# Two attention ends reordered, the first attention's loop written out, a unit's transposes put together

## The diff under test

In a unit of the first attention, the three groups of transposes stand together at its start, in three PSUM banks, ahead of the second Wo product of the unit behind (`i - 1`), which had ended that unit; the Q projection's first half follows. On DVE the low part of Q now comes before the maxima of score blocks 0 and 1; maxima and exponentials of blocks 2 and 3 move into the next unit. The three iterations of the loop over `g` are written out on every engine. At the end of both attentions the order is new: layer norm is split into sums, variance and norm, the norm itself moves from DVE to ACT (with a bias computed on POOL), and the first two gate and up products of the FFN are made in halves (`pe_gu_half`, 256 columns each) that start with the first batch that is normed, between the attention's last products. The last two output products of the second attention go behind the FFN's first step.

```diff
-        pT_bank, wo_bank = [bank_t[0], bank_t[1], bank_t[0]], [bank_b, bank_t[2]]
+        pT_bank, pT_tail_bank, wo_bank = (bank_o, bank_t[0], bank_t[1]), bank_t, (bank_b, bank_t[2])
...
         def pe_unit0(pe, g, i, last):
-            if not (last and i >= TAIL):
-                pe_pT(pe, g, i, 0, last)
-                pe_pT(pe, g, i, 1, last)
-                pe_q(pe, g, i + QLEAD, 0)
-            pe_pT(pe, g, i, 2, last)
+            for step in range(3):
+                pe_pT(pe, g, i, step, last)
+            if g or i:
+                pe_wo(pe, g, i - 1, 1)
+            pe_q(pe, g, i + QLEAD, 0)
             pe_pv(pe, g, i, last)
             pe_q(pe, g, i + QLEAD, 1)
+            if not last:
+                pe_jobs0(pe, g, i)
             pe_scores(pe, g, i + 2, 0)
             pe_scores(pe, g, i + 2, 1)
             pe_wo(pe, g, i, 0)
             pe_scores(pe, g, i + 2, 2)
             pe_scores(pe, g, i + 2, 3)
...
-            pe_wo(pe, g, i, 1)
...
         def ve_unit0(ve, g, i, last):
-            ve_pT(ve, g, i, 0, last)
-            ve_pT(ve, g, i, 1, last)
+            ve_max(ve, g, i + 1, 2)
+            ve_max(ve, g, i + 1, 3)
...
+            for step in range(3):
+                ve_pT(ve, g, i, step, last)
+            if g or i:
+                ve_add0(ve, g, i - 1, 1, 0)
+                ve_add0(ve, g, i - 1, 1, 1)
             ve_gain(ve, g, i)
-            ve_pT(ve, g, i, 2, last)
             ve_o(ve, g, i, last)
+            ve_q(ve, g, i + QLEAD)
             ve_max(ve, g, i + 2, 0)
             ve_max(ve, g, i + 2, 1)
-            ve_q(ve, g, i + QLEAD)
...
             ve_add0(ve, g, i, 0, 0)
             ve_add0(ve, g, i, 0, 1)
-            ve_max(ve, g, i + 2, 2)
-            ve_max(ve, g, i + 2, 3)
...
-            with pe.Fori(0, KV0 - 1) as g:
+            for g in range(KV0 - 1):
                 for i in range(UNITS0):
                     pe_unit0(pe, g, i, False)
...
         def pe_tail0_ffn(pe, g):
+            pe.wait_ge(l_hi, NT + 2)
+            pe_gu_half(pe, 0, 0, 0, 0, NT + 2)
             pe_wo(pe, g, 15, 0)
+            pe_gu_half(pe, 0, 1, 1, 0, NT + 2)
+            pe_ln(pe, 1, 1, ln1_banks[1])
             pe_wo(pe, g, 15, 1)
+            pe.wait_ge(l_hi, NT + 4)
+            pe_gu_half(pe, 0, 0, 0, SEQ, NT + 4)
+            pe_gu_half(pe, 0, 1, 1, SEQ, NT + 4)
...
+        def pe_gu_half(pe, n, m, ms, c0, lo_done):
...
+            for w, bank, _ in both:
+                for c in range(KC):
+                    for k, name in enumerate(w_hi):
+                        pe.matmul(bank[:, cols], t[name][:, ms % 2, w, c, :], xT_hi[:, c, cols],
+                                  start=c == 0 and k == 0, stop=False)
+                if w == 0:
+                    pe.wait_ge(l_lo, lo_done)
+            for w, bank, done in both:
+                for c in range(KC):
+                    mm = pe.matmul(bank[:, cols], t["gu_hi"][:, ms % 2, w, c, :], xT_lo[:, c, cols],
+                                   start=False, stop=c == KC - 1)
...
+        def pe_tail1_ffn(pe, jj):
+            pe.wait_ge(b_add, 2 * BATCH * KV1 - 1)
+            pe_ln(pe, 3, 0, ln3_banks[0])
+            pe_p1T(pe, jj, 6, True)
+            pe_o1(pe, jj, 6, 0)
+            pe.wait_ge(l_hi, 3 * NT + 2)
+            pe_gu_half(pe, 1, 0, 0, 0, 3 * NT + 2)
+            pe_o1(pe, jj, 6, 1)
+            pe.wait_ge(b_add, 2 * BATCH * KV1)
+            pe_gu_half(pe, 1, 1, 1, 0, 3 * NT + 2)
+            pe_ln(pe, 3, 1, ln3_banks[1])
+            pe_p1T(pe, jj, 7, True)
+            pe.wait_ge(l_hi, 3 * NT + 4)
+            pe_gu_half(pe, 1, 0, 0, SEQ, 3 * NT + 4)
+            pe_gu_half(pe, 1, 1, 1, SEQ, 3 * NT + 4)
+
+        def pe_tail1_last(pe, jj):
+            for c in range(TB):
+                pe_o1(pe, jj, 7, c, p1T_odd)
...
-            ve_o(ve, g, 14, True)
-            ve_ln_norm(ve, 1, 0)
...
+            ac_ln_norm(ac, 1, 0, 1)
             ac_o(ac, g, 14, True)
```

More of the change, by code:

```diff
@@ L406, in po_ln, with po_ln_bias, ac_ln_norm @@
                              ALU.pow).then_inc(l_rstd, 1)
+        def po_ln_bias(po, k, b, nmean_done):
+            po.wait_ge(l_var, BATCH * k + b + 1)
+            po.tensor_tensor(ln_bias[:, 2 * b:2 * b + 2], ln_mv[:, 2 * b:2 * b + 2, 0], neg_one[:, 0:2],
+                             ALU.mult).then_inc(l_nmean, 1)
+            po_ln(po, k, b)
+            po.wait_ge(l_nmean, nmean_done)
+            po.wait_ge(l_rstd, BATCH * k + b + 1)
+            po.tensor_tensor(ln_bias[:, 2 * b:2 * b + 2], ln_bias[:, 2 * b:2 * b + 2], ln_rstd[:, 2 * b:2 * b + 2],
+                             ALU.mult).then_inc(l_bias, 1)
+        def ac_ln_norm(ac, k, b, bias_done):
+            ac.wait_ge(l_bias, bias_done)
+            if b > 0:
+                ac.wait_ge(l_xn, NT * k + 2 * b)
+            for t in (2 * b, 2 * b + 1):
+                ac.activation(ln_out[:, t % 4, :], x_sb[:, t, :], ACT.Identity, bias=ln_bias[:, t:t + 1],
+                              scale=ln_rstd[:, t:t + 1]).then_inc(l_xn, 1)
         def ve_ln_norm(ve, k, b):
@@ L502, in pT_bank_of @@
         def pT_bank_of(i, step, last):
-            if last and i >= TAIL and step == 2:
-                return bank_a if i < 14 else bank_o
+            if last and i >= TAIL:
+                return pT_tail_bank[step] if step < 2 else bank_a if i < 14 else bank_o
             return pT_bank[step]
@@ L520, in pe_pT @@
                 pe.wait_ge(a_dup, per_g(UNITS0, g) + i + 1)
[L521 to L534, removed]
+            if step == 1 and i - 1 in VT_JOBS and not last:
+                pe.wait_ge(a_vTc, per_g(3, g) + 3 + VT_JOBS.index(i - 1) + 1)
+            if i - 1 in K_JOBS and not last and step > 0 and pT_bank[step] is job_bank_of(i - 1):
+                pe.wait_ge(a_klo, per_g(3, g) + 3 + K_JOBS.index(i - 1) + 1)
+            if i - 1 in V_JOBS and not last and step > 0 and pT_bank[step] is v_bank_of(i - 1):
+                pe.wait_ge(a_vlo, per_g(BATCH, g) + BATCH + V_JOBS.index(i - 1) + 1)
+            if i == 0 and step > 0:
+                pe.wait_ge(a_vlo, per_g(BATCH, g) + BATCH)
+            if step == 2 and last and i >= TAIL:
+                pe.wait_ge(a_qlo, KV0 * UNITS0)
             for j in range(4):
@@ L592, in pe_v, with pe_jobs0 @@
             mm.then_inc(a_v, 1)
-        def pe_unit0(pe, g, i, last):
-            if not (last and i >= TAIL):
-                pe_pT(pe, g, i, 0, last)
-                pe_pT(pe, g, i, 1, last)
-                pe_q(pe, g, i + QLEAD, 0)
-            pe_pT(pe, g, i, 2, last)
+        def pe_jobs0(pe, g, i):
+            if i == VT_JOBS[0]:
+                pe.wait_ge(a_wkv_lo, g + 2)
+            if i in VT_JOBS:
+                pe_vT(pe, job_bank, KV_ORDER[VT_JOBS.index(i)])
+            if i in K_JOBS and i != K_CTX_UNIT:
+                pe_k(pe, job_bank, K_LOOP[K_JOBS.index(i)])
+            if i in V_JOBS:
+                if i == V_JOBS[0]:
+                    pe.wait_ge(a_vTc, per_g(3, g) + 6)
+                pe_v(pe, v_bank_of(i), V_JOBS.index(i))
+        def pe_unit0(pe, g, i, last):
+            for step in range(3):
[3 more added lines that the diff above has]
+            pe_q(pe, g, i + QLEAD, 0)
             pe_pv(pe, g, i, last)
             pe_q(pe, g, i + QLEAD, 1)
+            if not last:
+                pe_jobs0(pe, g, i)
             pe_scores(pe, g, i + 2, 0)
@@ L607, in pe_unit0 @@
             pe_scores(pe, g, i + 2, 3)
[L608 to L621, removed]
-            pe_wo(pe, g, i, 1)
+            if i == K_CTX_UNIT and not last:
+                pe_k(pe, job_bank_of(i), 2)
         def pe_tail0(pe, g):
+            for step in range(3):
+                pe_pT(pe, g, TAIL, step, True)
+            pe_wo(pe, g, TAIL - 1, 1)
             for i in (12, 13):
@@ L637, in pe_tail0 @@
             pe_pv(pe, g, 14, True)
-            pe_pT(pe, g, 15, 0, True)
+            for step in range(3):
+                pe_pT(pe, g, 15, step, True)
             pe_wo(pe, g, 14, 0)
             pe.wait_ge(a_exp, 4 * KV0 * UNITS0 + 2)
[L641 to L645, removed]
+            pe.wait_ge(a_tlo, 3 * KV0 * UNITS0 - 2)
+            pe_ln(pe, 1, 0, ln1_banks[0])
             pe_wo(pe, g, 14, 1)
@@ L779, in ac_unit0 @@
             p = i // 4
[L780 to L783, removed]
+            if i - 1 == K_CTX_UNIT and not last:
+                ac_exp(ac, g, i + 1, 2)
+                ac_exp(ac, g, i + 1, 3)
+                ac_k(ac, g + 1, K_JOBS.index(i - 1), job_bank_of(i - 1), 2)
+            for step in range(3):
+                ac_pT(ac, g, i, step, last)
+            if not (i - 1 == K_CTX_UNIT and not last):
+                ac_exp(ac, g, i + 1, 2)
+                ac_exp(ac, g, i + 1, 3)
             if i % 4 == 1 and not (last and p + 1 >= PAIRS0):
@@ L793, in ac_unit0 @@
             ac_q(ac, g, i + QLEAD)
[L794 to L798, removed]
             if not last:
@@ L801, in ac_unit0 @@
```

(223 more changed lines are left out.)

88 lines of the change are left out of this document (52 added, 36 removed).

## The program it belongs to

```python
x = x + tanh(g_xattn[0]) * xattn0(layernorm(x), ctx)    # 32 heads, 4 kv heads, keys = 64 context + 256 latents
x = x + tanh(g_ffn[0])   * ffn0(layernorm(x))           # 512 -> 1376 -> 512
x = x + tanh(g_xattn[1]) * xattn1(layernorm(x), ctx, mask)  # 32 heads, 8 kv heads, 64 context keys, q and k normed
x = x + tanh(g_ffn[1])   * ffn1(layernorm(x))           # 512 -> 1792 -> 512
# attention: q = y @ Wq; softmax(q k^T * scale (+ mask)) v, then @ Wo
# ffn: (silu(y @ Wg^T) * (y @ Wu^T)) @ Wd^T
```

## Where the time went without the edit

| what | value |
|---|---|
| time, median of 3 runs | 1586.78 us |
| the profiled execution's own time / its span | 1584.82 us / 1583.0 us |
| PE, DVE, ACT, POOL busy, share of the span | 97%, 66%, 51%, 33% |
| PE busy, 80 to 200 us (units of the first attention) | 120.00 of 120.00 us |
| PE busy, 720 to 800 us (end of the first attention) | 72.28 of 80.00 us, granted clock 0.96 |
| PE busy, 770 to 775 us | 3.42 of 5.00 us, granted clock 0.52 |
| PE busy, 1350 to 1400 us (into the end of the second attention) | 44.86 of 50.00 us, granted clock 0.98 |
| PE busy, 1400 to 1405 us | 4.08 of 5.00 us, granted clock 0.50 |

### One profiled run, no edit

The page is one execution under the profiler, slowest core; times in us unless marked ns, Lnnn a source line. Parts: engine busy times, 40 slices in busy tenths (PEclk is TensorE's granted clock), DMA queues, the critical chain, the costliest instruction groups (busy, mean ns, idle before and its releaser), DMA issues.

```text
span 1583.0 us, 24806 instructions
## 1 busy us (share of the span) xinstructions
PE 1530.9 (97%) x8472; PEld 1310.2 (83%) x8472; DVE 1052.2 (66%) x2286; ACT 802.1 (51%) x1602; POOL 514.6 (33%) x373
## 2 busy tenths in 40 slices
PE   6999999999999999999899999999999999979998
PEld 5788887888788888888688787899999999957887
DVE  5677667776677676877741525888888888864232
ACT  4455455554455545555343334656666666535443
POOL 3111111111112111111244445667766776530000
PEclk9999999999999999999999999999999999989999
DMA  6000100000000000000022334011111211002222
GB/s 195 1 28 28 41 28 16 28 32 23 30 27 28 14 15 27 28 21 14 27 89 91 97 99 137 28 55 54 53 40 40 66 40 28 11 14 70 70 70 87
DMA packets 102492, 74.60 MB, mean 47 GB/s; under 512 B 33904, under 2 KB 89200, under 8 KB 102384
## 3 DMA queue, kind: packets, MB, share of 16 engines
q1 hardware_dynamic: 102384, 73.23, 15.6%
HBM read 71.12 MB, written 2.10 MB: 46 GB/s over the span
## 4 chain that ended last, share of the span: by engine, by line
PE 66%; issue 22%; DVE 6%; POOL 5%; ACT 1%; DMA 0%; SPq 0%; POOLq 0%; DVEq 0%; ACTq 0%
PE bank_a L453 14%; PE bank_s L453 11%; PE bank_t L1374 6%; PE bank_b L453 5%; PE bank_t L1087 5%; PE bank_s L1332 3%; PE bank_s L495 3%; PE bank_b L563 3%; PE bank_t L1363 2%; PE bank_t L563 2%; PE bank_t L536 2%; PE bank_t L453 2%; PE bank_b L1087 2%; POOL wq_lo L986 1%; POOL wo_lo L986 1%
## 5 line engine op out<-in xcount | busy, mean ns | idle before, releaser
L1005 POOL TENSOR_TENSOR prob<-prob,ones 128x256 f32<-128x256 f32 x64 | 39.2, 613 | 618.0 <-ACT prob L726 618.0
L726 ACT ACTIVATE prob<-bank_s,nmax 128x320 f32<-128x320 f32 x256 | 132.7, 523 | 131.1 <-DVE nmax L854 131.1
L453 PE MATMUL bank_a<-xT_hi,wq_hi 128*128 128x512 f32 (+1 forms) x512 | 179.6, 351 | 1.1 <-DVE qT_lo L864 1.1
L453 PE MATMUL bank_a<-xT_lo,wq_hi 128*128 128x512 f32 (+1 forms) x512 | 173.6, 339 | 0.0
L453 PE MATMUL bank_a<-xT_hi,wq_lo 128*128 128x512 f32 (+1 forms) x512 | 173.2, 338 | 0.0
L772 ACT ACTIVATE pT_hi<-bank_t 128x512 fp32r<-128x512 f32 x188 | 106.0, 597 | 106.1 <-PE bank_t L536 101.2
L854 DVE TENSOR_REDUCE nmax<-bank_s 128x1 f32<-128x320 f32 x256 | 115.7, 486 | 32.2 <-PE bank_s L495 32.2
L453 PE MATMUL bank_s<-xT_lo,gu_hi 128*128 128x512 f32 x300 | 118.7, 396 | 0.0
L453 PE MATMUL bank_s<-xT_hi,gu_hi 128*128 128x512 f32 x300 | 118.7, 396 | 0.0
L882 DVE SCALAR_TENSOR_TENSOR x_sb<-bank_b,gain,x_sb 128x512 f32<-128x512 f32 x128 | 95.2, 743 | 24.5 <-PE bank_b L563 24.4
L536 PEld LDWEIGHTS bank_t<-ident,prob 128*128 128x128 f32 x752 | 89.8, 141 | 24.8 <-issue 6.8
(11 more groups left out here) (279 smaller groups left out, 4618.8 us busy)
## 6 DMA issues: line engine op xcount, KB each, us to landing
stage<-in_wq SPq DMA_DIRECT2D x16, 512.0 KB, 3.7
stage<-in_wo SPq DMA_DIRECT2D x16, 512.0 KB, 3.7
stage<-in_wq1T SPq DMA_DIRECT2D x16, 512.0 KB, 3.6
stage<-in_wo1T SPq DMA_DIRECT2D x16, 512.0 KB, 3.7
stage<-in_wg0T SPq DMA_DIRECT2D x22, 256.0 KB, 3.0
stage<-in_wu0T SPq DMA_DIRECT2D x22, 256.0 KB, 3.4
stage<-in_wd0T SPq DMA_DIRECT2D x22, 256.0 KB, 3.4
stage<-in_wg1T SPq DMA_DIRECT2D x28, 128.0 KB, 2.3
```

Of the source, the lines that this page charges most:

```text
L453: mm = pe.matmul(out_ap, a(c), b(c), start=first and c == chunks[0] and n == 0, stop=last and c == chunks[-1] and n == len(passes) - 1)
L726: ac.activation(prob[:, i % 2, j, 0:KVL0], bank_s[j % 2][:, 0:KVL0], ACT.Exp, bias=nmax[:, j:j + 1], accum_out=rsum[:, i % 2, j:j + 1]).th ...
```

## Measured

Change in run time: -0.22%.

The change takes the kernel from 1585.98 us to 1582.46 us (medians of 12 runs each): ratio 0.9978, 95% interval 0.9969 to 0.9988, so 3.5 us faster. The profiled execution after has a span of 1579.1 us against 1583.0 us.

A forecast was written before the change was run, and what follows sets the result against it. The prediction took PE, busy in 97% of the span, to bound the kernel. It summed -6.5 (loop) - 16 (ends) - 3 (transposes) + 12 (new wait) to about -13 us: 1574 us, range 1557 to 1589.

The forecast's parts named there:

- The new wait: In each plain unit of the first attention, PE stalls about 0.3 us for the late maximum; some 39 units, 12 us lost.
- The 0.8 us: On DVE in a plain unit, Q's low part goes first, so the maximum starts near 719.0, 0.8 us late.
- The slack of 0.5 us: In a plain unit before, block 0's exponential is over at 719.33 and PE needs it at 719.82, 0.5 us later.
- The count: Some 39 units of the first attention have no extra projection to hide the new stall.
- The prediction's way to slower: New stall of 0.5 us in all 60 units, 30 us, and ends giving only 10 back: 1597 us; slower had chance 0.16.
- The ends: At both attentions' ends, idle time and clock loss estimated at 10 and 17 us; FFN half products fill part, 16 us back.
- The loop: First attention's two loop turns cost 4.8 us idle and slow first matmuls after the second; written out, 6.5 us less.
- The transposes together: In the units of the first attention, putting the transposes together saves at most 0.05 us a unit, 3 us.

## Looking back

### Why the prediction had the right terms and a gain too large by ten microseconds

The prediction was 1574 us, 13 us faster; measured were 1582.46 us, 3.5 us faster. Its sum had four terms: 6.5 us back from the loop that is written out, 16 us from the two ends, 3 us from the transposes, and 12 us lost to a new wait of TensorE. All four exist. The forecast sum (-13.5 us) missed the spans (-3.9 us) by 9.6 us. The new wait was too small by 8.9 us; the loop had a second half that was not seen, 2.7 us, and gains that nobody foresaw, 2.8 us, made up for it.

**The main cause of the measured outcome** is the order on VectorE in a unit of the first attention: the low part of Q now stands ahead of the maxima of the score blocks, and TensorE waits 0.53 us for the exponential in 39 units. With that order alone put back, the kernel took 1561.28 us, 21.2 us less than the change as made; with that swap alone made in the kernel before, it took 1616.77 us, 31 us more. Everything else in the change together is worth about 24 us, and this one order takes back 21.

**The new wait: right mechanism, size 0.3 us predicted, 0.53 us measured.** This is the step that failed most: "the maximum starts near 719.0, 0.8 us late, and PE stalls about 0.3 us", worked out as 0.8 us of delay less 0.5 us of slack. The 0.8 us were right: Q's last matmul to the maximum took 718.19 - 717.32 = 0.87 us before and 694.39 - 692.72 = 1.67 us after. The slack of 0.5 us was wrong. It was read from the end of ACT's record (719.33) to PE's start (719.82). But PE needs time behind that end: after the change ACT's record ends at 695.52 and PE starts at 695.67, 0.15 us later, so only 0.34 us were slack and 0.46 us became a stall. The first score matmul behind a wait then takes 0.22 us to the next (695.67 to 695.89), where it took 0.14 us before (719.82 to 719.96): 0.08 us more, in all 0.54 us, as the 0.53 us of a unit say. The starts, first before, then after:

```profile
717.32 0.40 PE L453 MATMUL bank_a<-xT_hi,wq_lo 128*128 128x512 f32 x1
...
719.82 0.30 PE L495 MATMUL bank_s<-k_hi,qT_hi 128*128 128x320 f32 x1
719.96 0.31 PE L495 MATMUL bank_s<-k_lo,qT_hi 128*128 128x320 f32 x1
```

```profile
695.33 0.19 ACT L767 ACTIVATION_READ_ACCUMULATOR prob<-bank_s,nmax 128x1 f32 x1
...
695.67 0.38 PE L524 MATMUL bank_s<-k_hi,qT_hi 128*128 128x320 f32 x1 [0.29 <-ACT prob L767]
695.89 0.30 PE L524 MATMUL bank_s<-k_lo,qT_hi 128*128 128x320 f32 x1
```

The Trainium skill, in "Perfetto Trace Analysis", section "Summary: the profiler window per engine type", lists the propagation of a semaphore among what a profile doesn't show for DVE and ACT; the 0.15 us here agree with that. The count was right: 39 units predicted, 39 new waits seen. So 12 us became 20.9 us. The prediction's way to slower had the size of the stall, 0.5 us, but put it in all 60 units.

**The ends: right in sum.** Predicted were 16 us back of an estimated 27 us of idle time and lost clock; the trace has 8.9 us at the first end and 6.6 us at the second, 15.5 us. The split was not said, and it is uneven: nearly all of the 10 us estimated for the first end came back, and 6.6 of 17 us at the second, of which some 0.6 us are units that got shorter for another reason (below). No run separates the parts of the new order. What is left there hangs on the softmax of the last units (waits of TensorE, PE, after the change, 1327 to 1424 us):

```profile
PE bank_t L1423 <- POOL prob1n L1977: 3.3, 1, 3.3
PE bank_t L1450 <- DVE p1T_lo L1774: 2.0, 1, 2.0
PE bank_t L1439 <- DVE vw_lo L1809: 1.3, 1, 1.3
```

The granted clock also fell less there: the lowest of 5 us steps in this end is 0.73, where it had been 0.50 (stretch, then busy time of PE, PEld, DVE, ACT and POOL, PE's clock, DMA):

```profile
1400.00:1405.00 5.00, 3.46 (x13) 2.99 (x14) 4.97 (x19) 1.45 (x3) 2.07 (x3) 0.73 0.23 52
```

**The loop: predicted 6.5 us less, by itself worth nothing.** With only the loop written out, the kernel took 1585.95 us against 1585.51 us. TensorE's turns (the jumps back to the loop's start) did go, 4.4 us less in the first attention, but the two turns of the second attention's loop, which nobody touched, then cost VectorE 2.3 to 2.5 us each, 4.7 us. Written out on all engines but VectorE the kernel took 1582.72 us, on VectorE alone 1591.85 us, both against 1585.76 us. With the second attention's loop written out as well, the changed kernel took 1577.70 us, 4.8 us less. The step that failed is the silent one, that a turn's cost belongs to its own loop. In the whole change the three passages from one kv head to the next, the loop's two turns and its exit, gain more than 4.4 us: the last unit of a head and the first of the next take 24.25, 25.54 and 22.63 us before, and 21.29 us each with the order on VectorE put back, 8.5 us less, as the new order also removes a wait for the low part of V that the turn had hidden. The 4.7 us in the second attention must be set against them, so the term came to 3.8 us. The trace shows what comes with these waits: from 1110 to 1322 us, around both turns of the second attention's loop, no packet of instructions is moved before the change, while with the first loop written out on VectorE one lies inside each of the two waits (after the change at 1118.53 us, in a wait from 1118.11 to 1120.45). The Trainium skill, in "Runtime: NRT & Kernel Launch", section "Instruction fetch mechanics", says that a taken branch to a target outside the window of two fetched pages stalls the engine until the page is there. By that rule the place of a loop in the code would decide. The packets in the waits of 2.3 to 2.5 us, with the loop's own code the same, agree with the stall; that the place decides is not shown, since no run moved the loop and did nothing else.

**The transposes together: near in size.** At most 0.05 us a unit, 3 us, were predicted; with the order on VectorE put back a unit is 10.49 us against 10.57 us before, 0.08 us, about 4 us in all. This is the gain of all that moved in the unit; the transposes were not moved alone. One unit of each of the first three heads grew by 0.8 us, with a new wait of 0.7 us for the low part of K, so that 2.7 us are left.

**Not foreseen:** apart from the turns, the units of the second attention are 0.12 us shorter in every kernel with the change (12.13 against 12.25 us), 3.4 us over 24 units (313.80 to 310.42 us with both loops written out), and the first FFN is 0.9 us longer. Neither comes with writing the loop out alone. In these units the matmuls of 256 columns start 0.117 us apart, and 0.119 us apart in every kernel without the whole change; at some 65 in a unit that is an estimated 0.12 us, so it can be all of it. Why they start closer together is open, and so is the FFN's 0.9 us.

Summed from the traces: +20.9 (wait), -8.5 (passages between heads), about -2.7 (the other units, as the rest of their stretch), -15.5 (ends), +4.7 and -3.4 (second attention), +0.9 and -0.5 (FFNs), +0.2 (start): -3.9 us, as the spans have it.

### What to carry to other kernels

When an operation is put ahead of another on an in-order engine, follow the chain from the new head to the engine that bounds the kernel, and take the slack between semaphore and start from a place where that engine really waits, not from the end of a record to a start that was not waiting: 0.15 us and a slower restart of 0.08 us turned a forecast stall of 0.3 us into one of 0.53 us, 39 times. Price a loop that is written out for every engine and for the other loops of the program, and try it alone. A change of several parts that hardly moves the time can hold a large gain and a large loss: here one swap of two lines was worth 21 us.

### What the runs showed of the hardware

- The wait at a loop's turn depends on more than the loop: VectorE waits 2.3 to 2.5 us at each turn of an unchanged loop once its earlier loop is written out, and not at all before. In each of these waits lies a packet on a queue that carries instructions, and no such packet is moved around the turns that cost nothing (1110 to 1322 us in the kernel before). TensorE waited 2.3 to 2.5 us at its turns in the first attention.
- After a wait of about 0.5 us TensorE kept the full clock (granted 1.00 through the units with the new wait, 80 to 720 us), while after the idle time of 4 to 5 us in the ends of the kernel before it ran at 0.50 to 0.52.
- The time counted as idle understates such waits: PE's 39 new waits are listed with about 0.29 us each (11.2 us), and putting the order back gave 20.9 us, 0.53 us each. Of the difference about 0.16 us is the modelled end of the matmul ahead (0.39 us long, where the next one starts 0.23 us later without a wait), and 0.08 us the slower start behind the wait.
